# Moving two elementwise products of the FFN between the scans of a fused Mamba and RWKV-FFN layer

### Which function is being tuned?

```python
xz = x @ in_proj_w.T; u, z = split(xz)              # 2048 channels each
u = silu(depthwise_conv4(u))
dt_in, B = split(u @ x_proj_w.T)                    # 1 and 16 columns
delta = softplus(dt_in * dt_w + dt_b)
h[t] = exp(A * delta[t]) * h[t-1] + delta[t] * B[t] # 2048 x 16 states
y = (h * B).sum(states) + u * D
x1 = layernorm(x + (y * silu(z)) @ out_w.T + out_b)
xr, xk = mixes of x1 with x1 shifted by one token
r = sigmoid(xr @ W_r.T)
v = square(relu(xk @ W_k.T)) @ W_v.T
out = layernorm(x1 + r * v)
```

### Which lines change?

In the program of VectorE the first gated product of a quarter stood at the end of the tile that computes it, behind the eighth pair of scans, and the second one in the next tile, ahead of its second pair. Now both stand in the next tile, the first behind its first pair of scans and the second behind its second pair. In TensorE's program the second residual add of that next tile stands behind 8 units of dense work, where it was behind 6; the first one stays ahead of all dense work of the tile.

```diff
 # TensorE, dense()
                     for n in job[key[0]](*key[1:]):
                         yield n
                         done += n
-                        if waiting and done >= 6:
+                        if waiting and done >= 8:
                             waiting = False
                             yield from v_plus_x1(rc, rq, 1)
 # VectorE, the loop over tiles
                 scans(g, 0)
             if oc == LAST:
                 residual(oc, oq, 0)
+            if live(rc):
+                gated(rc, rq, 0)
             if rc == LAST:
                 add_x1(rc, rq, 0)
+            if on:
+                scans(g, 1)
             if live(rc):
                 gated(rc, rq, 1)
-            if on:
-                scans(g, 1)
...
-            if live(c - 1) and m >= 12:
-                gated(c - 1, m - 12, 0)
```

### What does the profiler show before the change?

How to read it: one execution, slowest core, us unless ns; L and a number is a source line. 1 busy time by engine, 2 the same in 40 slices (tenths; PEclk the granted TensorE clock), 3 DMA queues, 4 the chain that set the end, 5 groups by cost and what they waited for, 6 DMA issues and landing times.

```text
span 3248.2 us, 51371 instructions; the slowest of 8 cores (3220.5 to 3248.2 us)
## 1 busy us (share of the span) xinstructions
PE 2589.4 (80%) x12640; PEld 1269.3 (39%) x12640; DVE 2868.4 (88%) x2956; ACT 2423.7 (75%) x3828; POOL 2695.0 (83%) x1220
## 2 busy tenths in 40 slices
PE   6457767878887888878888888888888888867786
PEld 2112223433443344433443334433444334432365
DVE  5567888899989999899999999999999999988874
ACT  3546765688877887688877888788877888766745
POOL 1678998889888998899989898989889898988850
PEclk9667877999999999999999999999999999977898
DMA  7778766755485555755566555755466555663450
GB/s 152 183 168 166 185 143 181 201 156 167 142 214 177 176 149 162 201 176 161 157 197 185 169 160 161 218 168 173 142 214 176 172 157 163 199 181 114 127 184 27
DMA packets 417841, 544.39 MB, mean 168 GB/s; under 512 B 45937, under 2 KB 334606, under 8 KB 412626
## 3 DMA queue, kind: packets, MB, share of 16 engines
q1 hardware_dynamic: 404690, 513.76, 53.3%
q0 software_dynamic: 12864, 27.34, 6.1%
HBM read 406.31 MB, written 176.69 MB: 179 GB/s over the span
## 4 chain that ended last, share of the span: by engine, by line
DVE 23%; PE 23%; issue 19%; POOL 14%; ACT 11%; DMA 7%; SPq 2%; DVEq 1%; ACTq 0%; POOLq 0%
DVE s_hall L1327 20%; PE p_d L651 14%; POOL s_hb L1526 10%; PE p_Y L651 5%; ACT s_dec L971 4%; POOL s_sp L1517 4%; PE p_e L651 3%; DMA dl_rows<-s_sp 2%; ACT L971 2%; DMA s_wb<-wout_bf 1%; DVE s_mix L1398 1%; DMA s_wx<-wx_bf 1%; SPq L432 1%; DVE s_stat L1375 1%; ACT L1052 1%
## 5 line engine op out<-in xcount | busy, mean ns | idle before, releaser
L1526 POOL TENSOR_TENSOR s_hb<-s_hall,s_brep 128x1024 fp32r<-128x1024 f32 x1024 | 2396.8, 2365 | 318.2 <-DVE s_hall L1327 255.6
L1327 DVE TENSOR_TENSOR_SCAN s_hall<-s_dec,s_state,p_B 128x512 f32<-128x512 f32 x2048 | 2454.8, 1258 | 125.1 <-ACT s_dec L971 62.0
L971 ACT ACTIVATE s_dec<-p_e 128x1024 f32<-128x1024 f32 x1024 | 1045.7, 1021 | 522.3 <-PE p_e L651 496.8
L651 PE MATMUL p_Y<-s_hb,s_sel 128*128 128x512 f32 x2048 | 823.1, 491 | 220.5 <-POOL s_hb L1526 217.5
L651 PE MATMUL p_e<-s_x,s_wx 64*128 64x512 bf16 x2048 | 425.4, 407 | 280.3 <-ACT s_dec L971 210.5
L651 PEld LDWEIGHTS p_Y<-s_hb,s_sel 128*128 128x128 f32 x2048 | 368.4, 209 | 428.4 <-issue 398.0
L651 PEld LDWEIGHTS p_e<-s_x,s_wx 64*128 64x128 bf16 x2048 | 113.6, 93 | 684.2 <-issue 684.2
L1517 POOL TENSOR_TENSOR s_sp<-s_f,s_sp 128x1026 bf16<-128x1026 f32 x128 | 272.4, 2128 | 97.5 <-ACT s_sp L1009 93.2
L651 PE MATMUL p_d<-s_xbf,s_wz 128*128 128x512 bf16 x1024 | 302.2, 397 | 0.7 <-DVE s_mix L1398 0.2
L651 PE MATMUL p_d<-s_xbf,s_win 128*128 128x512 bf16 x896 | 267.7, 403 | 4.3 <-ACT s_u L1045 2.8
L971 ACT ACT_TABLE_LOAD x128 | 164.2, 1283 | 48.0 <-PE p_e L651 43.1
(11 more groups left out here) (126 smaller groups left out, 2753.2 us busy)
## 6 DMA issues: line engine op xcount, KB each, us to landing
s_x<-dl_rows SPq DMA_DIRECT2D x512, 256.0 KB, 4.7
dl_rows<-s_sp SPq DMA_DIRECT2D x128, 512.0 KB, 3.0
dl_rows<-s_sp SPq DMA_DIRECT2D x256, 256.0 KB, 3.5
s_wz<-win_bf SPq DMA_DIRECT2D x128, 256.0 KB, 6.0
s_wx<-wx_bf SPq DMA_DIRECT2D x128, 256.0 KB, 4.9
s_win<-win_bf SPq DMA_DIRECT2D x112, 256.0 KB, 4.3
s_wb<-wout_bf SPq DMA_DIRECT2D x15, 1024.0 KB, 7.8
s_wkb<-wv_bf SPq DMA_DIRECT2D x30, 512.0 KB, 6.1
```

The source lines that it names most:

```text
L651: return pe.matmul(out, lhsT, rhs, start=first, stop=last, skip_group_check=True)
L971: act.activation(flat(dec_of(P)), p_e[:], AF.Exp).then_inc(a_exp, 1)
L1327: dve.tensor_tensor_scan(out=h_of(g, p)[:, j, :], data0=dec_of(P)[:, j, :], data1=p_B[:], initial=s_state[:, i:i + 1], op0=OP.mult, op1=OP ...
L1526: pool.tensor_tensor(out=s_hb[P % 3][:], in0=h_of(g, p)[:], in1=s_brep[g // KE % 2][:].unsqueeze(1).to_broadcast([128, 2, TC]), op=OP.mult ...
```

### How fast was the old version?

| what | value |
|---|---|
| time, median of 3 runs (lowest to highest) | 3242.37 us (3239.5 to 3282.04) |
| the profiled execution | 3249.79 us, span of the slowest core 3248.2 us |
| VectorE (DVE) busy | 2868.4 us, 88% |
| GpSimd (POOL) busy | 2695.0 us, 83% |
| TensorE (PE) busy | 2589.4 us, 80% |
| ScalarE (ACT) busy | 2423.7 us, 75% |
| all scans (L1327), VectorE | 2454.8 us, 2048 of 1258 ns |
| all gated products (L1359), VectorE | 43.5 us, 64 of 681 ns |

### Did it help?

Change in run time: +0.34%.

The changed kernel takes 3251.9 us (median of 19 runs, 3240.68 to 3340.96) against 3246.84 us (19 runs) for the kernel before on the same chips. The ratio is 1.0034, 95% interval 1.0018 to 1.0049: slower by about 11 us, surely by more than nothing and surely by less than 2%. Both medians hold some executions in which one die ran at a lower clock; the ratio leaves them out. The forecast was 3238 us, some 4 us faster than the kernel before.

A forecast was written before the change was run, and what follows sets the result against it. VectorE was taken to set the pace, busy 88% of the span. From 3242.4 us, 5 us won on product waits and 1 us lost on TensorE gave about 3238 us, range 3226 to 3252.

The forecast's parts named there:

- half of the second product's wait: VectorE, 700 to 3080 us: of 9.0 us idle before the gated products, about half, 5 us, was credited as won.
- The first add was to wait for the first product: TensorE's first residual add: its product comes 2.44 us later; about free in one tile, some tenths lost in some tiles.
- the strongest way to be slower: TensorE stands about 1 us before the first add in most of 28 tiles, delaying VectorE: 28 us, about 3265 us.
- that tile, with 0.6 us to spare: Tile of 1241 us: first product would end at 1244.2, ahead of TensorE's first residual add at 1244.83.
- The second add behind two more units: TensorE's second residual add: shifts 1.1 us of work, matching the later second product; 1 us taken off for all TensorE effects.

### Why was the prediction wrong?

**The main cause.** The kernel became slower, as far as the traces show it, mainly because of the smallest part of the change: TensorE's second residual add stands behind 8 units of dense work in place of 6. TensorE does exponents for the scans at fixed points of its dense work. With 6 units both halves of the add stood ahead of such a point; with 8 the point fell between them, and exponents that wait for a decay of ScalarE came into the midst of the add. ScalarE, which soon comes to the copy of that sum, then stood 1.17 us in each of the tiles 14, 15 and 0, 22.4 us in all from 700 to 3080 us, where it had not stood at all. The stretch from tile 12 of a chunk to tile 0 of the next took 0.96 us longer than in the kernel before. With the products moved and the add left behind 6 units ScalarE's waits are gone and the stretch is 0.15 us longer than before; with the add behind 8 units but kept in one piece ScalarE stands 0.45 us and the stretch is 0.11 us longer. With 10 units ScalarE stands 2.5 us in the tiles 14 and 15 and 7 to 9 us in tile 0, and the kernel takes 1.0271 times as long as before.

**How ScalarE's wait reaches VectorE.** From that copy of tile 14 on ScalarE works almost without a break, so it can't make the time good. The kernel after, core 1, ScalarE's timeline up to the copy of the states for which VectorE's next scans wait:

```profile
1589.69 1.01 ACT L971 ACTIVATE s_dec<-p_e 128x1024 f32<-128x1024 f32 x1
1590.71 1.28 ACT L1052 ACT_TABLE_LOAD   x1
1592.01 0.60 ACT L1052 ACTIVATE s_sz<-p_d 128x512 f32<-128x512 f32 x1
1592.62 1.28 ACT L971 ACT_TABLE_LOAD   x1
1593.92 1.02 ACT L971 ACTIVATE s_dec<-p_e 128x1024 f32<-128x1024 f32 x1
1594.84 0.20 ACT L978 ACTIVATE s_state<-s_hall 128x4 f32<-128x4 f32 x1
```

The copy of the sum began at 1582.06 and the copy of the states at 1594.84, 12.78 us later. In the kernel before they began at 1588.10 and 1600.88, also 12.78 us apart, so the 1.17 us pass through unchanged:

```profile
1600.88 0.20 ACT L978 ACTIVATE s_state<-s_hall 128x4 f32<-128x4 f32 x1
```

In the kernel after VectorE's scans then started 0.55 us late on this core; in the mean of all cores they waited 0.79 us there, and none before:

```profile
1595.18 2.45 DVE L1327 TENSOR_TENSOR_SCAN s_hall<-s_dec,s_state,p_B 128x512 f32<-128x512 f32 x2 [0.55 <-ACT s_state L978]
```

That a queue of ScalarE is strictly first in, first out, and that matmuls run in program order, is also what the Trainium skill states (PSUM — Partial Sum Buffer, Engine vs sequencer instructions); by that rule a copy that waits holds up every decay behind it, and the trace agrees (12.78 us in both kernels). The two table loads in this stretch took 1.28 us each. The Trainium skill (ScalarE: Activation LUTs, What ACT_TABLE_LOAD costs) has 1283 ns for the load, which agrees, and about 1380 ns more for a drain, which this trace does not show: the decay starts at 1593.92, 1.30 us after its load began, and the measurement decides.

**Step by step.**

- The prediction counted half of the second product's wait as won, 5 us in all. The wait did vanish, 9.0 us from 700 to 3080 us, all of it. But moving both products won nothing on balance. From tile 13 to 14 the move brought 0.66 us a chunk, near what I had credited. From tile 12 to 13 it took 0.53 us back: there VectorE waits for ScalarE's decays anyhow, and in the kernel before both products ran ahead of that wait. On core 1 the kernel before waited 0.71 us, did the first product, a pair of scans and the second product, and waited 0.83 us more; the kernel after did the scans in one go and the first product, and then waited 2.24 us for the decay, with the second product still to do. Before, then after:

```profile
1554.27 0.70 DVE L1359 TENSOR_TENSOR p_d<-p_d,s_r 128x512 f32<-128x512 f32 x1 [0.71 <-PE p_d L651]
...
1558.74 2.45 DVE L1327 TENSOR_TENSOR_SCAN s_hall<-s_dec,s_state,p_B 128x512 f32<-128x512 f32 x2 [0.83 <-ACT s_dec L971]
```

```profile
1551.57 2.45 DVE L1327 TENSOR_TENSOR_SCAN s_hall<-s_dec,s_state,p_B 128x512 f32<-128x512 f32 x2 [2.24 <-ACT s_dec L971]
```

This step failed too: it counted the wait ahead of the product as lost and the product itself as paid, but the wait moved to the next scan, and the second product had been free. The first product did the same on a smaller scale from tile 15 to 0, 0.21 us a chunk. So nothing of the 5 us was seen: with both products moved and the add left behind 6 units the kernel took 1.0014 times the time of before (0.9984 to 1.0043), and the stretch from tile 12 to tile 0 took 0.15 us longer.

- The first add was to wait for the first product at a cost of some tenths in some tiles, and a wait of 1 us in most tiles was named as the strongest way to be slower, 28 us. It hardly happened: TensorE waited 1.8 us for it in all, and with the first product alone moved the kernel took 1.0001 times the time of before. The reading of that tile, with 0.6 us to spare, was right.
- The second add behind two more units was to shift 1.1 us of TensorE's work, with 1 us counted as the loss on TensorE's side for everything together. This is the step whose failure cost the most: 0.8 to 1.0 us a chunk, 6 to 7 us in seven chunks. The prediction priced the add by its length and did not place it among TensorE's fixed points. In the tiles 14, 15 and 0 these stand at shares of 50 units; the one ahead of the fourth exponents is 0.28 x 50 = 14. The first add takes 4 units, so with 6 more the second add starts at 10 and both halves of 2 units fit; with 8 more it starts at 12, reaches 14 after one half, and is cut. That could have been counted from the code. The trace bears the count out in tile 13: there the tile has 56 units, the point is at 15.7, both halves fit, and ScalarE does not stand in the first six of the seven chunks; in the seventh, where the tile has 48 units and the point is at 14 again, it stands 1.26 us.
- The size. The measured 3251.9 us lie at the upper edge of the stated range, 3226 to 3252 us, but the change went the other way than forecast. The sum over a chunk, +0.95 us, times seven chunks gives 6.7 us, or 0.21%, inside the timed interval of 0.18% to 0.49% but below its middle of 0.34%. The rest, some 4 us, was not found in the tiles. Nor do whole chunks show the loss: from tile 1 to tile 8 the trace of the changed kernel is 0.8 us a chunk shorter than that of the kernel before (the other kernels: 0.2 shorter to 0.1 longer), and six chunks took 2232.1 us in the mean of the cores against 2230.9 before and 2230.0 with the add left behind 6 units. The end of the run differs as well. Behind the last product with silu(z) every core of the kernel before took 111 us, but the cores 4 and 5 of the changed kernel took 121.6 and 124.6 us; core 5, its slowest, had a mean granted clock of 0.79 of full speed from 3120 to 3240 us, against 0.90 on the same core before. Such a pair of cores, 120 to 123 us, also stands in the traces with the first product put back at the end of its tile, with the first product alone moved, and with both moved and the add behind 6 units, and in none of the other three variants, so it follows neither the products nor the add. Whether it has a share in the timed difference is open.

**What is shown and what is not.** The timed ratios of the variants from 1.0001 to 1.0021 have intervals of 0.2 to 0.3% to each side and do not by themselves tell the variants apart; that the add's place is the main cause rests on the single stretches of the traces, where the effects repeat, and on the run with 10 units, where the time moves by far more than its interval. That it makes the whole of the timed 11 us is not shown. The same stand of ScalarE lengthens the stretch from tile 14 to 15 by 0.21 us with the products at their old places and by 0.88 us with them at the new ones. A likely reason, not tested by itself, is that the second product's move had brought VectorE 0.66 us nearer to ScalarE one tile before: 0.88 less 0.21 is 0.67 us, so what that tile won, the next gave back.

### What carries over to other kernels?

Before moving an instruction in an engine that alternates between two streams by quota, count where the quota cuts, for an accumulation cut in two by a step that waits for another engine makes its reader wait for that engine too; give it to the scheduler in one piece. And before taking a product out of the way of a critical engine, ask what that engine would do in its place: if the next instruction waits for someone else, the product was free and the wait only moves.

### What did the runs show of the hardware that was not expected?

Only how steep the effect is: the second add behind 6, 8 and 10 units gave 1.0014, 1.0034 and 1.0271 times the time of before, with the products at their new places each time; the intervals of the first two overlap. The change of ScalarE's function from SiLU to Exp cost 1.30 us from the start of the load to the start of the decay.
